# One fused attention and mixture-of-experts kernel: a seed written head by head in the first block, and four steps of the rotary pairs in another order

## The chip, the cores and the metric

The kernel runs on one core of a Trainium2 chip. The metric is the device time of one execution in microseconds (us), as the median of several runs. A change of 0.3% is about 4 us here.

## The reference, cut to what matters

A layer of 2048 tokens with 256 features: latent attention with 16 heads, then a mixture of 16 experts of which each token takes two.

```python
q = (x @ wq).reshape(b, s, H, QH)            # H = 16 heads of 128 + 64
q_nope, q_pe = (q[..., :NOPE], q[..., NOPE:])
kva = x @ wkv_a                               # 64 latent columns + 64 rotary columns
q_pe = _rope(q_pe, cos, sin)
...
scores = jnp.einsum('bhqd,bhkd->bhqk', qs, ks_) * scale
scores = jnp.where(causal, scores, jnp.finfo(scores.dtype).min)
attn = jax.nn.softmax(scores, axis=-1)
out = jnp.einsum('bhqk,bhkd->bhqd', attn, v)
...
x = x + _layernorm(attention(_layernorm(x)))
x = x + _layernorm(experts(_layernorm(x)))
```

## The kernel before, in words

Every engine has its own program in one long block, and all order between engines is by semaphores that only count up. Each engine works strictly in the order in which its program is written.

**Blocks, pairs, tiles, slots.** The 2048 queries are cut into NC = 4 blocks of 512 columns (`qc` = 0 to 3). In each block the 16 heads are done as NP = 8 pairs (`p` = 0 to 7). A pair of block `qc` has KT = 4(qc+1) key tiles of 128 keys (`kt`), so pairs have 4, 8, 12 and 16 tiles. TensorE's `pair` gives each tile three slots: scores of the first head, then `between(3*kt)`; scores of the second head, then `between(3*kt+1)`; the product with the values of two tiles back (`values`, LAG = 2), then `between(3*kt+2)`. So the last two products of a pair stand in the first two tiles of the next. `between` holds work for the pair that comes next.

**Seeds.** Softmax needs the row maximum. It is found one pair ahead: TensorE makes units of raw scores (`max_unit`, L1590), VectorE takes their maxima (`maxima`, L1083, and the last step L1091 into `mrow`), TensorE spreads the maxima of one head over all partitions (`spread`, L1601, into one bank of PSUM), and VectorE copies them to SBUF (`widen`, L1099, `minus_m` in buffer D, semaphore `wide_done`). ScalarE then copies this into the score banks as a seed before the scores are added to it (`seed`, the copy L631 with `ps<-D`, semaphore `seeded`). A seed is two banks, one per head, 2 x 512 columns. There are two sets of score banks (ST_RING = 2), so the seed of tile `kt + 2` is written after the exponential (L738) of tile `kt`. The seeds of the next pair's first two tiles are therefore written in the last two iterations of this pair. TensorE waits for `seeded` once for both heads, ahead of the first head's scores (L1616; L1618 is the causal mask).

**Sums.** GpSimd adds the probability tiles (L545, L552); VectorE reduces the sum of a pair in the next pair (`part_sums`, L1135, at `sum_slot`).

**Rotary pairs.** In blocks 1 and 2 (`Q_IN_LOOP`) the queries of the block after are made inside the pairs. Even pairs make latent parts; odd pairs make rotary parts: at slots 1 and 8 TensorE projects half of the columns into bank BK_M (`project_half`, L1463 to L1465), VectorE turns them in place (`turns`, parts 0 and 1), ScalarE rounds them to 16 bits (`rot_high`, `stg<-ps`, after tiles 1 and 3, semaphore `rot_hi`), and VectorE takes what the rounding left (`turns`, part 4, L1074, semaphore `rot_lo`). Part n of half i is at slot 3 + 7i + n. Bank BK_M is shared: the second projection (slot 8), the spreads and, in pairs 2 to 4, `turn_xn2` and `logits` at slot `late(qc)` = 3*KT - 3 use it too. The first spread of an odd pair waits for the second `rot_lo`; the spread of the second head waits for the widening of the first.

**Output copy.** `values_out` (L631, `C<-ps`) takes the finished output of the pair before from bank BK_O, after tile LAG - 1 = 1, and `o_free` lets TensorE start this pair's own products (`values` with kt = 0, in tile 2).

**Positions that are written as numbers.** `TURN_UNITS` says how many units an odd rotary pair makes in each of its first 12 slots (10 in all), then one per slot; `spread_slots` gives the slots of the two spreads and widenings, for TensorE and VectorE alike.

Of the kernel before, what the change touches and what calls it, by code (L numbers as in the profile page):

```python
# [36 lines left out]
NP = H // 2  # L37
CQ = 512
NC = S // CQ
TC = CQ // P  # L40
# [13 lines left out]
LAG = 2  # L54
ST_RING, MX_RING, P_RING = 2, 2, 4
# [20 lines left out]
def attention_moe(nc, x, wq, wkv_a, wkv_b, wo, kv_scale, gate_w, bias, sh_gate, sh_up, sh_down,  # L76
                  ex_gu, ex_down, c32_d, c16_d, out):
    with ExitStack() as ctx:  # L78
# [3 lines left out]
        def sem(name):  # L82
# [95 lines left out]
        minus_m = D[:, 2048:4096].rearrange("p (r s q) -> p r s q", r=2, s=2)  # L178
# [22 lines left out]
        ps = ctx.enter_context(nc.psum_tensor("ps", [P, 8, 512], F32))  # L201
# [18 lines left out]
        tab_in = [sem(f"tab_in_{g}") for g in range(NC)]  # L220
        q_moved = [sem(f"q_moved_{i}") for i in range(12)]

        mx_ready, mx_free, m_ready, primed, seeded = map(sem, (
            "mx_ready", "mx_free", "m_ready", "primed", "seeded"))
        wide_ready, wide_done = map(sem, ("wide_ready", "wide_done"))
        st_ready, exp_done, pv_done, sum_done, l_done, o_free = map(sem, (
            "st_ready", "exp_done", "pv_done", "sum_done", "l_done", "o_free"))
# [26 lines left out]
        CR_EXP, CR_PV, CR_SUM, CR_MX, CR_L, CR_O, CR = ST_RING, P_RING, P_RING, MX_RING, 2, 1, 2  # L254

        def tiles_of(qc):

            return TC * (qc + 1)

        def units(qc):  # L260

            return 2 * tiles_of(qc)
# [10 lines left out]
        def spread_slots(qc, p):  # L273

            nq = qc + (p == NP - 1)
            first = units(nq) // 2 + 3 - (nq > qc == 0) * 2
            if Q_IN_LOOP(qc):
                first = max(first, 15)
            return first, min(units(nq) + 2, 3 * tiles_of(qc))

        def sum_slot(qc, p):

# [10 lines left out]
        def Q_IN_LOOP(qc):  # L293

            return qc in (1, 2)
# [30 lines left out]
        def first_kt(qc):  # L326
            return sum(NP * tiles_of(q) for q in range(qc))
# [289 lines left out]
        def _(act):  # L617
# [12 lines left out]
            def copy(dst, src, scale=1.0):  # L630
                return nc.scalar.activation(dst, src, ACT.Copy, scale=scale)  # L631
# [49 lines left out]
            def seed(qc, p, kt):  # L681
# [7 lines left out]
                act.wait_ge(exp_done, CR_EXP - ST_RING + first_kt(qc) + p * tiles_of(qc) + kt + 1)  # L689
                copy(ps[:, bk:bk + 2, c0:], minus_m[:, p % 2, :, c0:]).then_inc(seeded, 1)  # L690

            def stage_free(G, slot):

                if G < 2 * NG:
                    if G > 1:
                        act.wait_ge(*moved(G - 2, slot))
                elif slot < 2:
                    act.wait_ge(*moved(G - 1, slot + 2))
                else:
                    act.wait_ge(*moved(G, slot - 2))  # L700
# [22 lines left out]
            def scores_to_probs(qc, p):  # L723
                KT = tiles_of(qc)
                n0 = first_kt(qc) + p * KT
                cuts = (KT // 2, KT - 5)
                G = (qc + 1) * NG + p // 2
                for kt in range(KT):
                    n = n0 + kt
                    c0 = max(kt - TC * qc, 0) * P  # L730
                    act.wait_ge(st_ready, n + 1)

                    act.wait_ge(pv_done, n + 1)
                    act.wait_ge(sum_done, n + 1)
                    if qc == p == 0 and kt in (0, 2):

                        act.wait_ge(rot_lo, 4 * NG - 4 + kt)
                    nc.scalar.activation(Pr[:, kt % P_RING, :, c0:], ps[:, 2 * (kt % ST_RING):2 * (kt % ST_RING) + 2, c0:],  # L738
                                         ACT.Exp, scale=SM_SCALE).then_inc(exp_done, 1)
                    if qc == p == 0 and kt in (0, 1):  # L740
                        rot_high(2 * NG - 1, kt)
                    if Q_IN_LOOP(qc) and p % 2 and kt in (1, 3):
                        rot_high(G, kt // 2)
                    if p < NP - 1 or kt < KT - ST_RING:
                        seed(qc, p, kt + ST_RING)
                    if kt == LAG - 1 and p:
                        values_out(qc, p - 1)
                    if qc == NC - 1 and kt in cuts:
                        cut_expert(p, cuts.index(kt))
                    if Q_IN_LOOP(qc):  # L750
                        if p % 2 == 0 and kt in (0, 3):
                            lat_high(G, kt // 3, BK_M)
                    if qc and p in (2, 3) and kt == KT - 1:
                        xn2_high(qc - 1, p - 2, BK_M)
                    if qc and p == 4 and kt == KT - 1:
                        logits_out(qc - 1, BK_M)
# [144 lines left out]
        def _(dve):  # L901
# [152 lines left out]
            def turns(G, slot):  # L1054

                i, part = (slot - 3) // 7, (slot - 3) % 7
                half = slice(i * CQ // 2, (i + 1) * CQ // 2)
                tab = table_of(G // NG)
                one, two = ps[:, BK_M, 0:CQ // 2], ps[:, BK_M, CQ // 2:]
                if part == 0 and i < 2:  # L1060
                    if i == 0:
                        dve.wait_ge(tab_in[G // NG], 16)
                    dve.wait_ge(qb_ready, 4 * G + 3 + i)
                    V.tensor_tensor(ra, one, tab[:, 0, half], ALU.mult)
                    link(V.tensor_tensor(rc, one, tab[:, 1, half], ALU.mult))
                    link(V.tensor_tensor(one, two, tab[:, 1, half], ALU.mult))
                if part == 1 and i < 2:
                    V.tensor_tensor(one, ra, one, ALU.subtract)
                    link(V.tensor_tensor(two, two, tab[:, 0, half], ALU.mult))
                    V.tensor_tensor(two, rc, two, ALU.add).then_inc(rot_done, 1)  # L1070
                if part == 4 and i < 2:
                    st = stage_of(G, 2 + i)
                    dve.wait_ge(rot_hi, 2 * G + i + 1)
                    V.tensor_tensor(st[:, 1], ps[:, BK_M, :], st[:, 0], ALU.subtract).then_inc(rot_lo, 1)  # L1074
# [383 lines left out]
        def _(pe):  # L1458
# [147 lines left out]
            def scores(qc, p, kt, s):  # L1606

                j = kt - TC * qc
                c0 = max(j, 0) * P
                keys = slice(kt * P, (kt + 1) * P)  # L1610
                bk = 2 * (kt % ST_RING) + s
                qh, ql = (qt(qc, 2 * p + s, w)[:, c0:] for w in range(2))
                if s == 0:
                    pe.wait_ge(seeded, first_kt(qc) + p * tiles_of(qc) + kt + 1)
                for k, v in ((KTh, qh), (KTh, ql), (KTl, qh)):
                    ins = T.matmul(ps[:, bk, c0:], k[:, keys], v, start=False, stop=True, skip_group_check=True)  # L1616
                if j >= 0:
                    ins = T.matmul(ps[:, bk, c0:c0 + P], identb, mask_kq, start=False, stop=True,  # L1618
                                   skip_group_check=True)
                if s:  # L1620
                    ins.then_inc(st_ready, 1)
# [94 lines left out]
            for qc in range(NC):  # L1716
                KT = tiles_of(qc)
# [198 lines left out]
```

## Time and profile before

| | |
|---|---|
| median of 3 runs | 1365.43 us (1362.52 to 1366.48) |
| the profiled execution, its own time | 1358.93 us |
| its span in the trace | 1357.1 us |
| TensorE busy | 1175.3 us, 87% |
| VectorE, ScalarE, GpSimd busy | 820.3, 804.2, 732.4 us (60%, 59%, 54%) |
| mean granted clock of TensorE | 0.959 |
| attention blocks 0 to 3, from the first to the last exponential | 131.3 to 209.6, 244.3 to 440.2, 477.1 to 762.5, 798.5 to 1136.8 us |

Between blocks stand the output projection and the first normalisations; ahead of block 0 the weights and the first queries; after block 3 the experts. A busy share is an average over all of these, so the waits are read pair by pair. The idle time that a timeline row shows is counted from the modelled end of the matmul before it.

### The profile page before, as it was taken

What the parts mean: (1) busy time and instruction counts of PE and PEld (TensorE: products, weight loads), DVE (VectorE), ACT (ScalarE), POOL (GpSimd) and SP (SyncE); (2) the same over time, 40 slices, a digit from 0 to 9 for tenths busy, and PEclk for the clock granted to TensorE, in tenths of its full rate; (3) what the DMA queues carried; (4) which work ended last, traced back from release to release, by engine and by line L of the source; (5) the groups of instructions that cost most, each with busy time, mean ns of one, the idle gap of its engine ahead of it and who ended that gap; (6) DMA issues with size and microseconds to landing.
All of it is one profiled execution on the core that took longest, in us unless ns stands there. A gap on an engine that the chain in (4) does not pass through costs nothing. (4 is left out here: it accounts for less than half of the span.)

```text
span 1357.1 us, 20133 instructions
## 1 busy us (share of the span) xinstructions
PE 1175.3 (87%) x6856; PEld 575.2 (42%) x6861; DVE 820.3 (60%) x1830; ACT 804.2 (59%) x1242; POOL 732.4 (54%) x444
## 2 busy tenths in 40 slices
PE   3988898999999799999999889999999998578720
PEld 2533446434444633333433543333333334467620
DVE  6555666666566756565556775665556524665537
ACT  3634563665665376666666457777777785356632
POOL 0055431455455266656665547877777786235535
PEclk9998999999999999999999899999999998799975
DMA  9046200110001010000010111000000000157754
GB/s 277 30 93 136 68 1 1 47 24 24 17 24 43 14 48 16 16 16 16 16 32 9 31 12 55 24 1 24 24 24 13 12 24 16 55 124 207 183 133 140
DMA packets 63032, 70.28 MB, mean 52 GB/s; under 512 B 10080, under 2 KB 52448, under 8 KB 62816
## 3 DMA queue, kind: packets, MB, share of 16 engines
q1 hardware_dynamic: 56656, 56.26, 15.0%
q0 software_dynamic: 4864, 10.51, 3.6%
q10 hardware_dynamic: 1424, 2.38, 0.7%
q8 instruction: 51, 0.84, 0.3%
q14 instruction: 37, 0.30, 0.1%
HBM read 37.50 MB, written 14.83 MB: 39 GB/s over the span
## 5 line engine op out<-in xcount | busy, mean ns | idle before, releaser
L552 POOL TENSOR_TENSOR D<-D,B 128x1024 f32<-128x1024 f32 (+3 forms) x256 | 513.0, 2004 | 161.4 <-ACT B L738 146.8
L1083 DVE TENSOR_REDUCE mxp<-ps 128x1 f32<-128x512 f32 (+3 forms) x640 | 386.1, 610 | 300.3 <-PE ps L1590 211.4
L738 ACT ACTIVATE B<-ps 128x1024 f32<-128x1024 f32 (+1 forms) x320 | 286.0, 894 | 242.3 <-PE ps L1616 161.0
L1634 PE MATMUL ps<-B,kv 128*64 128x512 f32 (+3 forms) x1280 | 303.0, 553 | 10.8 <-ACT C L631 9.9
L631 ACT ACTIVATE ps<-D 128x1024 f32<-128x1024 f32 (+1 forms) x320 | 287.6, 899 | 27.2 <-DVE D L1099 16.9
L1616 PE MATMUL ps<-A,KTh 128*128 128x512 f16 (+3 forms) x768 | 208.5, 354 | 3.6 <-ACT ps L631 3.6
L545 POOL TENSOR_TENSOR D<-B 128x1024 f32<-128x1024 f32 (+1 forms) x32 | 71.0, 2217 | 209.0 <-ACT B L738 193.1
L1590 PE MATMUL ps<-KTh,A 128*128 128x512 f16 (+3 forms) x384 | 135.8, 356 | 2.9 <-DVE mxp L1083 1.9
L1616 PE MATMUL ps<-A,KTl 128*128 128x512 f16 (+3 forms) x384 | 135.4, 353 | 0.0
L1616 PEld LDWEIGHTS ps<-A,KTh 128*128 128x128 f16 x768 | 63.4, 98 | 101.1 <-issue 54.7
L1634 PEld LDWEIGHTS ps<-B,kv 128*64 128x64 f32 x1280 | 63.9, 135 | 99.4 <-issue 72.9
L1590 PEld LDWEIGHTS ps<-KTh,A 128*128 128x128 f16 x384 | 37.2, 97 | 115.4 <-DVE mxp L1083 74.2
L631 ACT ACTIVATE C<-ps 128x256 f16<-128x256 f32 (+2 forms) x112 | 52.5, 469 | 50.9 <-PE ps L1793 16.6
L571 POOL DMA_INDIRECT B<-xn_rows,tok_i x48 | 45.4, 945 | 50.3 <-PE ps L1793 49.3
L1616 PE MATMUL ps<-WEh,KTh 128*128 128x512 f16 (+3 forms) x256 | 67.2, 346 | 5.5 <-ACT ps L631 5.5
L1616 PE MATMUL ps<-WEl,KTh 128*128 128x512 f16 (+3 forms) x256 | 65.9, 340 | 4.8 <-ACT ps L631 4.8
L582 POOL DMA_INDIRECT token_map<-c,where_i x32 | 32.1, 1003 | 69.8 <-DVE where_i L1257 61.3
L631 ACT ACTIVATE B<-ps 128x256 f32<-128x256 f32 (+2 forms) x148 | 52.1, 358 | 22.8 <-PE ps L1753 13.7
L1099 DVE COPY D<-ps 128x512 f32<-128x512 f32 x64 | 43.9, 687 | 25.6 <-PE ps L1601 25.5
L1463 PE MATMUL ps<-xnTh,WQh 128*128 128x512 f16 (+1 forms) x160 | 55.4, 346 | 3.0 <-DVE WEl L1190 1.7
L1618 PE MATMUL ps<-c 128*128 128x128 bf16 x256 | 56.4, 220 | 0.0
L1593 PE MATMUL ps<-c 128*128 128x128 bf16 x256 | 56.3, 221 | 0.0
(264 smaller groups left out, 1811.5 us busy)
## 6 DMA issues: line engine op xcount, KB each, us to landing
results<-B SPq DMA_DIRECT2D x64, 128.0 KB
xnTl<-in_L_ffn_experts_gate_up SPq DMA_DIRECT2D x16, 256.0 KB, 2.8
A<-in_L_attn_wq SPq DMA_DIRECT2D x4, 768.0 KB, 21.6
B<-in_L_attn_x SPq DMA_DIRECT2D x5, 512.0 KB, 6.0
D<-in_L_attn_wo SPq DMA_DIRECT2D x2, 1024.0 KB, 20.9
A<-C SPq DMA_DIRECT2D x16, 128.0 KB, 2.4
A<-C SPq DMA_DIRECT2D x32, 64.0 KB, 2.0
A<-stg SPq DMA_DIRECT2D x16, 128.0 KB, 2.3
```

What stands on the lines that cost most here:

```text
L545: ins = nc.gpsimd.tensor_tensor(acc[:, :, c0:], Pr[:, 0, :, c0:], Pr[:, 1, :, c0:], ALU.add)
L552: nc.gpsimd.tensor_tensor(acc[:, :, c0:], acc[:, :, c0:], Pr[:, kt % P_RING, :, c0:], ALU.add).then_inc(sum_done, 1)
L571: nc.gpsimd.indirect_dma_start(out=dst, out_offset=None, in_=rows, in_offset=bass.IndirectOffsetOnAxis(ap=index, axis=0)).then_inc(done, 16)
L631: return nc.scalar.activation(dst, src, ACT.Copy, scale=scale)
L738: nc.scalar.activation(Pr[:, kt % P_RING, :, c0:], ps[:, 2 * (kt % ST_RING):2 * (kt % ST_RING) + 2, c0:], ACT.Exp, scale=SM_SCALE).then_in ...
L1083: V.tensor_reduce(mxp[:, s, i4, kc:kc + 1], ps[:, BK_X + j % MX_RING, 0:w], AX.X, ALU.max).then_inc(mx_free, 1)
L1463: T.matmul(dst, ah, bh, start=first, stop=False)
L1590: ins = T.matmul(ps[:, b, 0:w], qt(qc, 2 * p + s, 0)[:, i4 * P:(i4 + 1) * P], KTh[:, kc * CQ:kc * CQ + w], start=True, stop=(kc < qc))
L1593: ins = T.matmul(ps[:, b, w - P:w], identb, mask_qk, start=False, stop=True)
L1616: ins = T.matmul(ps[:, bk, c0:], k[:, keys], v, start=False, stop=True, skip_group_check=True)
L1618: ins = T.matmul(ps[:, bk, c0:c0 + P], identb, mask_kq, start=False, stop=True, skip_group_check=True)
L1634: ins = T.matmul(ps[LORA * s:LORA * (s + 1), BK_O, c0:], kv[:, kt, 0:LORA], Pr[:, kt % P_RING, s, c0:], start=(kt == 0), stop=(kt == KT - 1))
```

## The change

Four edits:

1. In block 0, the seed of the first tile of the next pair is written in two parts, one per head (`seed_head`). The first head's part needs only the first widening and stays after the exponential of tile 2 (of 4); the second head's part comes after the exponential of tile 3, ahead of the seed of the next pair's second tile. TensorE waits for the first part (`head_seeded`) ahead of the first head's scores and for `seeded` ahead of the second head's. Pairs 1 to 7 get their first seed in this way, so seven times.
2. In the odd pairs of blocks 1 and 2 the output copy comes ahead of the first rounding and of the seed after it.
3. In the same pairs the second remainder is taken one slot earlier (slot 13 for 14).
4. In the same pairs the spread and the widening of the second head come two slots later (20 for 18 in block 1, 28 for 26 in block 2; in pair 7 the limit 3*KT gives 24 as before in block 1, and 36 for 34 in block 2).

```diff
-            return first, min(units(nq) + 2, 3 * tiles_of(qc))
+            second = units(nq) + (4 if Q_IN_LOOP(qc) and p % 2 else 2)
+            return first, min(second, 3 * tiles_of(qc))
...
+            def seed_head(p, s):
+
+                act.wait_ge(wide_done, 2 * p + s + 1)
+                act.wait_ge(exp_done, CR_EXP - ST_RING + p * TC + 1)
+                copy(ps[:, s, :], minus_m[:, p % 2, s, :]).then_inc((head_seeded, seeded)[s], 1)
...
-                    if Q_IN_LOOP(qc) and p % 2 and kt in (1, 3):
+                    turning = Q_IN_LOOP(qc) and p % 2
+                    if kt == LAG - 1 and turning:
+                        values_out(qc, p - 1)
+                    if turning and kt in (1, 3):
                         rot_high(G, kt // 2)
-                    if p < NP - 1 or kt < KT - ST_RING:
+                    if qc == 0 and p < NP - 1 and kt >= KT - ST_RING:
+                        seed_head(p + 1, kt - KT + ST_RING)
+                    if (p < NP - 1 or kt < KT - ST_RING) and not (qc == 0 and kt == KT - ST_RING):
                         seed(qc, p, kt + ST_RING)
-                    if kt == LAG - 1 and p:
+                    if kt == LAG - 1 and p and not turning:
                         values_out(qc, p - 1)
...
-                if part == 4 and i < 2:
+                if (i, part) in ((0, 4), (1, 3)):
...
-                if s == 0:
+                by_head = qc == kt == 0 and p
+                if by_head and s == 0:
+                    pe.wait_ge(head_seeded, p)
+                if s == int(bool(by_head)):
                     pe.wait_ge(seeded, first_kt(qc) + p * tiles_of(qc) + kt + 1)
```

ScalarE's program at the end of pair 1 of block 0, before. `B<-ps` is an exponential, `ps<-D` a seed, `C<-ps` the output copy; the first row is the exponential of tile 2:

```order
L738 ACTIVATE B<-ps 128x2x256 [waits sum_done,pv_done,st_ready]
L631 ACTIVATE ps<-D 128x1024 [waits exp_done,wide_done]
L738 ACTIVATE B<-ps 128x2x128 [waits sum_done,pv_done,st_ready]
L631 ACTIVATE ps<-D 128x2x384 [waits exp_done]
L738 ACTIVATE B<-ps 128x1024 [waits sum_done,pv_done,st_ready]
```

The same place in the changed program (its lines are one to fifteen further down):

```order
L745 ACTIVATE B<-ps 128x2x256 [waits sum_done,pv_done,st_ready]
L632 ACTIVATE ps<-D 128x512 [waits exp_done,wide_done]
L745 ACTIVATE B<-ps 128x2x128 [waits sum_done,pv_done,st_ready]
L632 ACTIVATE ps<-D 128x512 [waits exp_done,wide_done]
L632 ACTIVATE ps<-D 128x2x384 [waits exp_done]
L745 ACTIVATE B<-ps 128x1024 [waits sum_done,pv_done,st_ready]
```

The seed of 1024 columns has become two of 512, on either side of the exponential of tile 3.

ScalarE's program in pair 1 of block 1 before, from the exponential of tile 1 (`stg<-ps` is the rounding):

```order
L738 ACTIVATE B<-ps 128x1024 [waits sum_done,pv_done,st_ready]
L631 ACTIVATE stg<-ps 128x512 [waits q_moved_8,rot_done]
L631 ACTIVATE ps<-D 128x1024 [waits exp_done]
L631 ACTIVATE C<-ps 128x512 [waits pv_done]
L738 ACTIVATE B<-ps 128x1024 [waits sum_done,pv_done,st_ready]
```

And in the changed program:

```order
L745 ACTIVATE B<-ps 128x1024 [waits sum_done,pv_done,st_ready]
L632 ACTIVATE C<-ps 128x512 [waits pv_done]
L632 ACTIVATE stg<-ps 128x512 [waits q_moved_8,rot_done]
L632 ACTIVATE ps<-D 128x1024 [waits exp_done]
L745 ACTIVATE B<-ps 128x1024 [waits sum_done,pv_done,st_ready]
```

The output copy has moved from third to first; rounding and seed keep their order.

VectorE's program in the same pair before, from the last step of the second turn. `stg<-ps,stg` is the second remainder, `D<-ps` a widening, `Lp<-D` the part sums:

```order
L1070 TENSOR_TENSOR ps<-WEl,ps 128x256 [waits dve_seq]
L1083 TENSOR_REDUCE mxp<-ps 128x1 [waits mx_ready] x3
L1074 TENSOR_TENSOR stg<-ps,stg 128x512 [waits rot_hi]
L1083 TENSOR_REDUCE mxp<-ps 128x1 [waits mx_ready]
L1099 COPY D<-ps 128x512 [waits wide_ready]
L1083 TENSOR_REDUCE mxp<-ps 128x1 [waits mx_ready] x2
L1091 TENSOR_REDUCE mrow<-mxp 128x4 [waits wide_ready,mx_free]
L1099 COPY D<-ps 128x512 [waits wide_ready]
L1135 TENSOR_REDUCE Lp<-D 128x32 [waits sum_done]
```

And in the changed program:

```order
L1082 TENSOR_TENSOR ps<-WEl,ps 128x256 [waits dve_seq]
L1095 TENSOR_REDUCE mxp<-ps 128x1 [waits mx_ready] x2
L1086 TENSOR_TENSOR stg<-ps,stg 128x512 [waits rot_hi]
L1095 TENSOR_REDUCE mxp<-ps 128x1 [waits mx_ready] x2
L1111 COPY D<-ps 128x512 [waits wide_ready]
L1095 TENSOR_REDUCE mxp<-ps 128x1 [waits mx_ready] x2
L1103 TENSOR_REDUCE mrow<-mxp 128x4 [waits wide_ready,mx_free]
L1147 TENSOR_REDUCE Lp<-D 128x32 [waits sum_done]
L1111 COPY D<-ps 128x512 [waits wide_ready]
```

The remainder now stands ahead of the third unit instead of behind it, and the second widening behind the part sums instead of ahead of them.

## Rows read from the trace of the kernel before

**Rows 1.** Busy time by stretch; columns: stretch and length, PE, PEld, DVE, ACT, POOL, clock, DMA.

```profile
161.04:171.03 9.99, 8.94 (x74) 4.89 (x72) 6.60 (x13) 6.07 (x10) 4.14 (x4) 1.00 0.00 1
244.25:265.19 20.94, 20.94 (x121) 8.85 (x119) 11.80 (x22) 14.61 (x19) 13.22 (x7) 1.00 0.26 76
265.19:291.21 26.02, 23.60 (x147) 10.78 (x146) 17.70 (x36) 15.06 (x19) 13.21 (x7) 1.00 0.08 21
762.49:798.52 36.03, 28.66 (x162) 23.12 (x159) 27.92 (x100) 14.56 (x29) 8.44 (x9) 0.91 0.05 6
1194.00:1306.60 112.60, 87.22 (x739) 71.73 (x739) 61.34 (x211) 71.57 (x247) 46.56 (x49) 1.00 0.68 175
```

**Rows 2.** Waits of TensorE, 131 to 209 us (block 0): total us, times, longest.

```profile
PE ps L1616 <- ACT ps L631: 7.3, 7, 1.1
```

**Rows 3.** Waits of TensorE, 262 to 440 us (block 1).

```profile
PE ps L1634 <- ACT C L631: 4.6, 4, 1.3
PE ps L1601 <- DVE mrow L1091: 2.1, 3, 0.7
PE ps L1601 <- DVE stg L1074: 1.9, 3, 0.6
```

**Rows 4.** Waits of TensorE, 507 to 762 us (block 2).

```profile
PE ps L1634 <- ACT C L631: 4.4, 4, 1.1
...
PE ps L1601 <- DVE stg L1074: 1.5, 3, 0.5
```

**Rows 5.** Timeline of TensorE, block 0, end of pair 4: start, length, instruction.

```profile
177.37 0.87 PE L1634 MATMUL ps<-B,kv 128*64 128x384 f32 x4
179.28 0.61 PE L1616 MATMUL ps<-WEl,KTh 128*128 128x512 f16 x2 [1.05 <-ACT ps L631]
179.73 0.38 PE L1616 MATMUL ps<-WEl,KTl 128*128 128x512 f16 x1
...
180.11 0.60 PE L1616 MATMUL ps<-WEl,KTh 128*128 128x512 f16 x2
```

**Rows 6.** Timeline of ScalarE, the same place.

```profile
178.20 1.03 ACT L631 ACTIVATE ps<-D 128x1024 f32<-128x1024 f32 x1 [2.41 <-DVE D L1099]
179.17 0.37 ACT L738 ACTIVATE B<-ps 128x256 f32<-128x256 f32 x1
```

**Rows 7.** Timeline of VectorE, the same place.

```profile
176.27 0.68 DVE L1099 COPY D<-ps 128x512 f32<-128x512 f32 x1
177.48 0.69 DVE L1099 COPY D<-ps 128x512 f32<-128x512 f32 x1 [0.53 <-PE ps L1601]
```

**Rows 8.** Timeline of TensorE, block 1, pair 1.

```profile
272.81 1.08 PE L1634 MATMUL ps<-B,kv 128*64 128x512 f32 x4 [1.08 <-ACT C L631]
...
282.82 0.40 PE L1601 MATMUL ps<-c,mrow 128*128 128x128 bf16 x4 [0.62 <-DVE stg L1074]
...
286.43 0.38 PE L1601 MATMUL ps<-c,mrow 128*128 128x128 bf16 x4 [0.69 <-DVE mrow L1091]
...
289.49 0.61 PE L1616 MATMUL ps<-A,KTh 128*128 128x512 f16 x2
```

**Rows 9.** Timeline of ScalarE, block 1, pair 1.

```profile
269.17 1.02 ACT L738 ACTIVATE B<-ps 128x1024 f32<-128x1024 f32 x1 [1.91 <-PE ps L1616]
...
270.73 0.60 ACT L631 ACTIVATE stg<-ps 128x512 f16<-128x512 f32 x1 [0.53 <-DVE ps L1070]
...
272.17 0.59 ACT L631 ACTIVATE C<-ps 128x512 f32<-128x512 f32 x1
...
287.93 1.03 ACT L631 ACTIVATE ps<-D 128x1024 f32<-128x1024 f32 x1
```

**Rows 10.** Timeline of VectorE, block 1, pair 1.

```profile
272.38 0.68 DVE L1074 TENSOR_TENSOR stg<-ps,stg 128x512 f16<-128x512 f32 x1
...
286.86 0.69 DVE L1099 COPY D<-ps 128x512 f32<-128x512 f32 x1 [0.57 <-PE ps L1601]
287.46 1.23 DVE L1135 TRANSPOSE_TENSOR_REDUCE Lp<-D 128x32 f32<-128x1024 f32 x1
```

More of the change, by code:

```diff
@@ L221, in attention_moe @@
         q_moved = [sem(f"q_moved_{i}") for i in range(12)]
-        mx_ready, mx_free, m_ready, primed, seeded = map(sem, (
-            "mx_ready", "mx_free", "m_ready", "primed", "seeded"))
+        mx_ready, mx_free, m_ready, primed, seeded, head_seeded = map(sem, (
+            "mx_ready", "mx_free", "m_ready", "primed", "seeded", "head_seeded"))
         wide_ready, wide_done = map(sem, ("wide_ready", "wide_done"))
```

## The prediction, made before the changed kernel ran

> **What bounds the kernel now.** The page comes first: TensorE is busy for 87% of the span and no other engine for more than 60%. That is an average, so the second view is busy time by stretch. In an even pair of block 1 TensorE is busy for all of 20.94 us; in the odd pair behind it 23.60 of 26.02, and in a pair of block 0 8.94 of 9.99 [rows 1]. Inside the attention blocks TensorE is the bound, and what it idles there goes into the end time one for one, since every stage behind starts from what the one before has made. The third view is the waits of TensorE by block. Block 0 has one kind: 7 waits of 1.05 us, for a seed [rows 2]. Blocks 1 and 2 have two kinds that this change touches in both: for ScalarE's output copy (4 each, 4.6 and 4.4 us) and for VectorE's second remainder (3 each, 1.9 and 1.5 us); block 1 has a third, for the last step of the maxima (3, 2.1 us) [rows 3, 4]. All lie in the pairs that the change edits. The fourth view is the timeline at each kind, for what stands behind the wait once it is gone.
>
> **Edit 1, the seed by heads.** VectorE ends the first widening at 176.95 and the second at 178.17 [rows 7]. ScalarE waits 2.41 us for the second, copies both banks from 178.20 for 1.03 us, and TensorE starts the next pair's scores at 179.28 [rows 5, 6]. After the change the first head's copy can start at about 177.0. Its length is that of a copy of 512 columns; the output copies of that size take 0.59 [rows 9]. So it ends by 177.6, the exponential of tile 3 (0.37, [rows 6]) fits in before 178.2, and the second head's copy runs from 178.20 to 178.8. TensorE is free when its product, 0.87 long from 177.37, is issued, at about 178.2 [rows 5]. The first head's scores and what follows them take 0.83 (179.28 to 180.11, [rows 5]), so the second head is wanted at 179.05 and its seed is there 0.2 earlier. The wait goes altogether: 7.3 us for seven pairs. ScalarE's extra cost is 2 x 0.59 - 1.03 = 0.15 us a pair, hidden: the seed of the second tile then ends at about 179.5, and the exponential behind it waits for scores that end at 180. What is late next in such a pair is nothing; TensorE would run without a gap, with VectorE at 6.60 and ScalarE at 6.07 of 8.9 us [rows 1].
>
> The Trainium skill speaks against such a split: VectorE: DVE Perf Modes, the section on the TRN2 errata, has every ScalarE instruction with a source in SBUF pay 224 cycles whatever its size, 0.19 us by the page's clock. The 0.15 of the rows comes near it. By either figure the sum is the same as long as the wait of 2.41 us covers the copy; uncovered it would be 7 x 0.19 = 1.3 us by the page.
>
> **Edit 2, output copy ahead of rounding.** In an odd pair ScalarE ends an exponential at 270.19, idles 0.53 us for VectorE's turn, rounds from 270.73, writes a seed, and only at 272.17 takes the output copy, which ends at 272.76; TensorE's product starts at 272.81 after 1.08 us of idling [rows 8, 9]. With the copy first it runs from 270.2 to 270.8, nearly all of it in the hole of 0.53, so rounding and seed are late by 0.1 us at most, and the exponential of tile 2 is earlier. What the copy reads, the last product of the pair before, was issued about when the exponential of tile 1 started, so it is done. TensorE then goes straight on to its product, the two units and the second projection, which waits for the first remainder. That one runs from 272.38 to 273.06 [rows 10]; it is held there by the unit ahead of it, not by the rounding (which ends at 271.33), so it does not move. The product would end at about 272.7 and the units half a microsecond later, at 273.2: it just clears the remainder. So the whole wait goes, 4.6 + 4.4 = 9.0 us, with 0.2 us at risk in pair 7, where the waits of up to 1.3 are longer than this margin.
>
> **Edit 3, the second remainder one slot earlier.** TensorE stands 0.62 us in block 1 and 0.50 in block 2 for it, at the first spread [rows 3, 4, 8]. Ahead of it VectorE now has one unit fewer, and that unit was itself waited for; the rounding it needs ends more than 0.5 us before. It gains more than the wait, 3.4 us in all. The unit that is pushed behind it costs nothing unless it holds up the unit after next, for which there is a tile's time.
>
> **Edit 4, the second spread two slots later.** The wait of 0.69 us three times (2.1) goes in block 1 [rows 3, 8]. But the next pair's first seed hangs on this widening. Before, the widening started 0.43 after the spread (286.86 for 286.43), the seed ran from 287.93 to 288.96, and TensorE wanted it at 289.49 [rows 8 to 10]. Now TensorE goes on at 285.74, with about 0.45 for the second head's scores (half of the 0.83 above, an estimate) and 1.0 for a product; the spread stands at about 287.2, the widening runs from 287.6 to 288.3 (the part sums, 1.23 long, now ahead of it, have had since 286.3), the seed from 288.3 to 289.35. TensorE would want it at 288.8 and gets it at 289.4. So 0.5 to 0.6 of the 0.69 comes back as a wait for the seed; net 0.1 to 0.2 a pair. In pair 3 of block 1 `turn_xn2` at slot 21 also waits for this widening, with the same end. Block 2 has no such wait and ample room. I take 0.5 us in all; the ends are 2.1, if the seed is not late, and -0.9, if the widening is later still by half a microsecond.
>
> **The sum.** 7.3 + 9.0 + 3.4 + 0.5 = 20.2 us of idle time as the profile counts it. It counts from the modelled end of a matmul, while undisturbed ones start before that end: the row at 179.28 is 0.61 long and the next starts after 0.45 [rows 5]. So a wait is worth 0.05 to 0.16 more than its row shows; for 21 waits I take 0.1 each, 2.1. Together 22.3 us. The profiled span of 1357.1 becomes 1334.8, and its own time of 1358.93 becomes 1336.6. The median of the three runs shown, 1365.43, is 6.5 above the profiled run; less 22.3 it is **1343**. That is 1.6%.
>
> **Rivals.**
> *Second head late.* If ScalarE's second copy or TensorE's second wait is slower than I have it, so that the second head's seed comes as late as the whole seed does now (179.23), TensorE waits 0.2 in each pair: 7 x 0.2 = 1.4 less. If with it edit 2 frees only half of its wait, because the first remainder or a unit is late (the clearance above is 0.1 us), another 4.5 goes. The gain is 16, the time 1349. For it: both margins are thin. Against: every engine there has room.
> *Moved, not removed.* The widening of edit 4 comes so late that odd pairs of block 1 give back 0.3 each and the gaps of edit 3 turn into waits for units: 0.9 + 3.4 + 0.5 less, a gain of 17.5, 1348.
> *Hidden anyway.* The time saved could be waited for later, at a transfer. Against: the expert weights are fetched on signals from the attention itself, and in the stretch between blocks 2 and 3 TensorE is busy for 28.66 of 36.03 [rows 1]. Then 1362 to 1366.
> *Slower.* The one way I see is the clock. All stages shift, and TensorE's granted clock is 0.91 between blocks 2 and 3 and 1.00 in the last dense stretch from 1194 us, where TensorE is busy for 87.22 of 112.60 [rows 1]. If that stretch ran at the lower of the two levels (1.2 for 2.4 GHz) for longer, each such microsecond would cost up to 0.5; it decides from 45 us more of it, and all 112 would make it 1343 + 56 = 1399. Nothing in the attention's rows asks for it, as waits only get shorter. Between blocks the same would cost 1 or 2 us at most, either way.
> The Trainium skill, Perfetto Trace Analysis, section on matmul optimizations, says that the matmul engine scales with its use, so that back-to-back matmuls are to be wanted: by that rule the change is no risk to the clock inside the blocks, and the rows' 1.00 there agrees.
>
> **How the numbers follow.** As worked out 0.70; the two partial cases together 0.22; hidden 0.04; slower 0.02; more than 27 us gained 0.02. The range is 1335 to 1351: below, the full 2.1 of edit 4, waits worth 0.16 more, and a set of runs as fast as half the way to the profiled one; above, the partial cases with 2 us of spread. 0.3% is 4 us, about what a measurement of this kernel can tell. Faster by more than that 0.94, within it 0.04, slower 0.02.
>
> **What would show it.** Right: pairs 1 to 7 of block 0 are 1.1 us shorter (8.9 for 9.98 from exponential to exponential), with no wait of TensorE for a seed; the product with the first values in odd pairs follows its unit without a wait; no wait of a spread for the remainder; in block 1 a new wait of 0.5 for the seed at the end of pairs 1, 3 and 5. Odd pairs of block 1 shorter by about 2.0, of block 2 by 1.8. Block 3 and all behind it unchanged in length. Wrong: a wait for `head_seeded` or for the second head's seed, a wait of the second projection for the first remainder, or a longer stage behind the attention.

## The result, and the profile after

| | before | after |
|---|---|---|
| median (8 runs each, timed side by side) | 1365.27 us | 1334.70 us |
| lowest and highest | 1361.75, 1367.58 | 1332.28, 1336.96 |
| ratio after/before, 95% interval | | 0.9779 [0.9765, 0.9794] |
| the profiled execution: time, span | 1358.93, 1357.1 | 1336.78, 1335.0 |

The change gives 30.6 us (28.1 to 32.1 by the interval). The prediction was 1343, a gain of 22.3, with a range that began at 1335: faster, as forecast, but by more than the forecast, and 0.3 us below the range; a gain of more than 27 us had been given a chance of 0.02. The two profiled executions differ by 22.1, as forecast; the timed runs do not. Most of what follows is about these 8 us.

The page of the changed kernel begins with the busy times:

```profile
PE 1176.4 (88%) x6856; PEld 576.2 (43%) x6861; DVE 818.9 (61%) x1830; ACT 805.4 (60%) x1249; POOL 732.5 (55%) x444
```

TensorE does the same work as before (1175.3 us); what has gone is idle time. Busy time by stretch, with the columns of [rows 1]: pair 3 of block 0, pairs 0 and 1 of block 1, an odd pair of block 2, the stretch between blocks 2 and 3, and the last dense stretch.

```profile
157.59:166.46 8.87, 8.87 (x74) 4.89 (x72) 6.48 (x13) 6.17 (x11) 4.14 (x4) 1.00 0.00 1
236.94:259.20 22.26, 22.26 (x126) 9.39 (x124) 11.96 (x22) 14.77 (x19) 13.22 (x7) 0.98 0.25 71
259.20:283.11 23.91, 23.27 (x147) 10.87 (x146) 17.63 (x36) 15.08 (x20) 13.22 (x7) 1.00 0.09 23
495.92:530.77 34.85, 34.52 (x193) 14.57 (x193) 22.78 (x44) 23.29 (x28) 22.64 (x11) 1.00 0.06 16
742.01:776.21 34.20, 28.04 (x165) 21.10 (x163) 27.09 (x99) 14.50 (x29) 8.54 (x9) 0.96 0.06 6
1173.00:1285.70 112.70, 87.23 (x739) 72.02 (x739) 61.37 (x211) 71.37 (x247) 47.52 (x50) 1.00 0.69 179
```

The pair of block 0 is 8.87 for 9.99, with TensorE busy throughout; the odd pair is 23.91 for 26.02, with 0.64 idle for 2.42 [rows 1]. The last stretch is as long as before. Two rows that no edit touches moved: pair 0 of block 1 is 1.3 longer, with TensorE busy for all of it in both (granted clock 0.98 for 1.00), and the stretch between blocks 2 and 3 is 1.8 shorter (0.96 for 0.91).

The waits of TensorE in blocks 0, 1 and 2 of the changed kernel (total us, times, longest), which answer to [rows 2 to 4]:

```profile
PE ps L1613 <- DVE D L1111: 0.3, 1, 0.3
...
PE ps L1631 <- ACT ps L632: 1.7, 3, 0.6
PE ps L1602 <- DVE mxp L1095: 1.2, 3, 0.5
PE ps L1475 <- DVE WEl L1202: 0.8, 2, 0.6
PE ps L1541 <- DVE D L1111: 0.6, 1, 0.6
...
PE ps L1602 <- DVE mxp L1095: 1.8, 5, 0.7
PE ps L1475 <- DVE WEl L1202: 0.8, 2, 0.5
PE ps L1631 <- ACT ps L632: 0.6, 1, 0.6
```

The output copy (`C`), the remainder (`stg`) and the last step of the maxima (`mrow`) are gone from the list, and so are the seven seed waits of block 0. Block 1 has the seed three times (L1631): 0.60 in pairs 1 and 5, which is new, and 0.46 in pair 7, which it had before too. `turn_xn2` waits once (L1541), in pair 3.

Block 0, end of a pair, on TensorE (compare [rows 5]), ScalarE [rows 6] and VectorE [rows 7]:

```profile
172.80 0.87 PE L1649 MATMUL ps<-B,kv 128*64 128x384 f32 x4
173.60 0.61 PE L1631 MATMUL ps<-WEl,KTh 128*128 128x512 f16 x2
174.42 0.59 PE L1631 MATMUL ps<-WEl,KTh 128*128 128x512 f16 x2
```

```profile
172.41 0.60 ACT L632 ACTIVATE ps<-D 128x512 f32<-128x512 f32 x1 [1.19 <-DVE D L1111]
172.95 0.37 ACT L745 ACTIVATE B<-ps 128x256 f32<-128x256 f32 x1
173.63 1.33 ACT L632 ACTIVATE ps<-D 128x512 f32<-128x512 f32 x2 [0.31 <-DVE D L1111]
```

```profile
171.70 0.68 DVE L1111 COPY D<-ps 128x512 f32<-128x512 f32 x1
172.91 0.69 DVE L1111 COPY D<-ps 128x512 f32<-128x512 f32 x1 [0.53 <-PE ps L1613]
```

The first head's seed starts at 172.41, as soon as its widening ends (171.70 + 0.68), and the exponential of tile 3 follows. TensorE starts the next pair's scores at 173.60, 0.80 after the product was started, with no idle time; the second head's scores follow at 174.42 and find their seed, which ran from 173.63 (the row is the second head's and the next tile's seed together). The copy of 512 columns takes 0.60, the one of 1024 took 1.03.

Block 1, pair 1, on TensorE [rows 8], ScalarE [rows 9] and VectorE [rows 10]:

```profile
265.36 0.39 PE L1602 MATMUL ps<-KTh,A 128*128 128x512 f16 x1
265.68 1.08 PE L1649 MATMUL ps<-B,kv 128*64 128x512 f32 x4
...
279.14 0.40 PE L1613 MATMUL ps<-c,mrow 128*128 128x128 bf16 x4
...
281.38 0.60 PE L1631 MATMUL ps<-A,KTh 128*128 128x512 f16 x2 [0.60 <-ACT ps L632]
```

```profile
264.11 0.59 ACT L632 ACTIVATE C<-ps 128x512 f32<-128x512 f32 x1
264.74 0.60 ACT L632 ACTIVATE stg<-ps 128x512 f16<-128x512 f32 x1
265.24 1.02 ACT L632 ACTIVATE ps<-D 128x1024 f32<-128x1024 f32 x1
...
280.30 1.03 ACT L632 ACTIVATE ps<-D 128x1024 f32<-128x1024 f32 x1 [1.47 <-DVE D L1111]
```

```profile
266.39 0.68 DVE L1086 TENSOR_TENSOR stg<-ps,stg 128x512 f16<-128x512 f32 x1
...
278.27 1.23 DVE L1147 TRANSPOSE_TENSOR_REDUCE Lp<-D 128x32 f32<-128x1024 f32 x1
279.58 0.69 DVE L1111 COPY D<-ps 128x512 f32<-128x512 f32 x1
```

The output copy ends at 264.70, and TensorE's product follows its unit at 265.68 without a wait. The last spread is at 279.14, its widening at 279.58, the seed at 280.30, and TensorE stands 0.60 for it: the wait of 0.69 for the maxima has moved there, as the prediction said.

### The profile page after: what moved, and what is told of

It is laid out like the page before. It is cut to its first block and busy times, and to the rows that moved or that the text cites. A ratio compares the mean times of both kernels' runs of the same rounds, so it can differ in the third digit from the quotient of the medians.

```text
span 1335.0 us, 20147 instructions
## 1 busy us (share of the span) xinstructions
PE 1176.4 (88%) x6856; PEld 576.2 (43%) x6861; DVE 818.9 (61%) x1830; ACT 805.4 (60%) x1249; POOL 732.5 (55%) x444
## 5 line engine op out<-in xcount | busy, mean ns | idle before, releaser
L632 ACT ACTIVATE ps<-D 128x1024 f32<-128x1024 f32 (+3 forms) x327 | 288.2, 883 | 24.9 <-DVE D L1111 15.0
L1631 PE MATMUL ps<-A,KTh 128*128 128x512 f16 (+3 forms) x768 | 209.6, 355 | 4.8 <-ACT ps L632 4.8
L1631 PE MATMUL ps<-A,KTl 128*128 128x512 f16 (+3 forms) x384 | 136.3, 355 | 0.0
L1631 PEld LDWEIGHTS ps<-A,KTh 128*128 128x128 f16 x768 | 63.9, 98 | 101.0 <-issue 52.9
L583 POOL DMA_INDIRECT token_map<-c,where_i x32 | 32.1, 1004 | 69.2 <-DVE where_i L1269 60.7
L1631 PE MATMUL ps<-WEh,KTh 128*128 128x512 f16 (+3 forms) x256 | 66.7, 344 | 2.9 <-ACT ps L632 2.9
L1631 PE MATMUL ps<-WEl,KTh 128*128 128x512 f16 (+3 forms) x256 | 65.8, 340 | 0.6 <-ACT ps L632 0.6
```

## The experiments

Pair lengths below are read from the traces, from a pair's first exponential to the next pair's, in us. They repeat: in two traces of the kernel before all pairs agree to 0.1, but for pair 0 of block 3 (43.09 and 44.37).

**Theory A** is the prediction's own: every wait of TensorE that goes comes off the end time, and the four terms add. The rivals put the 8 us elsewhere: in one edit that is worth more than its waits, or in differences that come without the change. A third, **C**, came out of the first four runs.

### One edit at a time

Each of the four is the kernel before with one edit of the diff above and nothing else. e1_heads:

```diff
+                    if qc == 0 and p < NP - 1 and kt >= KT - ST_RING:
+                        seed_head(p + 1, kt - KT + ST_RING)
+                    if (p < NP - 1 or kt < KT - ST_RING) and not (qc == 0 and kt == KT - ST_RING):
                         seed(qc, p, kt + ST_RING)
```

> The kernel before with edit 1 alone (seed by heads in block 0). Theory A (each edit removes a wait of TensorE that sits on the path, and the terms add): 7.3 to 7.8 us faster, pairs of block 0 8.87 us apart for 9.98, blocks 1 and 2 as before. Theory B (the runs gained 30.6 us where the two profiled spans differ by only 22.1, so one of the edits is worth more in the timed runs than its waits in the trace): whichever edit carries the excess of 8 us shows a ratio of times clearly beyond its waits; if it is this one, about 16 us.

e2_copy_first:

```diff
+                    if kt == LAG - 1 and turning:
+                        values_out(qc, p - 1)
                     if turning and kt in (1, 3):
...
-                    if kt == LAG - 1 and p:
+                    if kt == LAG - 1 and p and not turning:
```

> The kernel before with edit 2 alone (output copy ahead of the rounding in the odd pairs of blocks 1 and 2). Theory A: 1.15 us in each of eight odd pairs, 9.2 us faster, of which pairs 7 give up to 0.2 back to the first remainder. Theory B, if the excess is here: about 17 us.

e3_remainder:

```diff
-                if part == 4 and i < 2:
+                if (i, part) in ((0, 4), (1, 3)):
```

> The kernel before with edit 3 alone (second remainder one slot earlier). Theory A: 0.78 us in three pairs of block 1 and 0.66 in three of block 2, by start-to-start distances of the rows, 4.3 us faster (3.4 by the idle times alone). Theory B, if the excess is here: about 12 us.

e4_spread:

```diff
-            return first, min(units(nq) + 2, 3 * tiles_of(qc))
+            second = units(nq) + (4 if Q_IN_LOOP(qc) and p % 2 else 2)
+            return first, min(second, 3 * tiles_of(qc))
```

> The kernel before with edit 4 alone (second spread two slots later in odd rotary pairs). Theory A: the wait of 0.69 for the maxima goes in three pairs of block 1 and 0.5 to 0.6 of each comes back as a wait for the next pair's seed; 0.5 to 1 us faster, which these rounds can hardly tell from nothing; in the trace a new wait of TensorE for ScalarE's seed at the end of pairs 1 and 5 of block 1 and for the widening in pair 3. Rival: the seed is not late and 2.5 us are gained, without a new wait.

| edit alone | predicted, with its share of the 2.1 | pairs in its trace | timed gain, by the ratio | ratio [95%] |
|---|---|---|---|---|
| 1 | 8.0 | 1.11 x 6, 1.01 in pair 0: 7.7 | 8.0 | 0.9941 [0.9919, 0.9962] |
| 2 | 9.8 | 1.15 x 6, 1.16 x 2: 9.2 | 13.5 | 0.9901 [0.9872, 0.9929] |
| 3 | 4.0 | 0.80 x 3, 0.67 x 3: 4.4 | 5.7 | 0.9958 [0.9939, 0.9977] |
| 4 | 0.5 | 0.18 x 2, 0.09, 0.12 x 3: 0.8 | 4.2 | 0.9969 [0.9945, 0.9993] |

The kernel before had a median of 1363.52 beside them (28 runs). The four ratios multiply to 0.9771, against 0.9779 for the change: the edits do add. In the traces each does what A says; the pairs of the four sum to 22.1 us. But edit 2 gains 4.3 more than its pairs show (its interval, 9.7 to 17.5 us, begins just above their 9.2), and edit 4, whose pairs show 0.8, gains 4.2 (1.0 to 7.5). By theory A's rival, one edit was to carry the whole excess (16 us for edit 1, 17 for edit 2 or 12 for edit 3): only edit 2's interval reaches its figure.

The waits of TensorE in block 1 with edit 4 alone show what it turns into:

```profile
PE ps L1617 <- ACT ps L632: 1.7, 3, 0.6
...
PE ps L1530 <- DVE D L1100: 0.6, 1, 0.6
```

The three waits for `mrow` (2.1) are gone. Two waits of 0.6 for the seed and one of 0.6 by `turn_xn2` stand in their place.

In two of these traces something else showed. Pair 7 of block 1 lasts 25.54 in the trace of the kernel before, 27.16 with edit 1 and 27.08 with edit 3, neither of which touches it; pair 7 of block 2 lasts 38.57 with edit 3, for 36.94. In all three TensorE's granted clock falls inside the pair. Busy time by stretch of both pairs with edit 3 alone (the columns of [rows 1]):

```profile
413.35:440.43 27.08, 24.04 (x137) 10.62 (x137) 18.34 (x38) 13.09 (x17) 12.48 (x6) 0.94 0.07 19
723.68:762.25 38.57, 35.98 (x191) 14.82 (x191) 25.84 (x50) 21.21 (x25) 21.88 (x10) 0.96 0.12 35
```

The same stretch of the kernel before, where it didn't fall:

```profile
414.62:440.16 25.54, 22.50 (x137) 10.22 (x137) 18.35 (x38) 13.09 (x17) 12.49 (x6) 1.00 0.08 22
```

With the same 137 matmuls TensorE is busy for 24.04 where it was 22.50. So **theory C**: the wait of up to 1.3 us for the output copy in pairs 7, behind shorter ones, lets the clock fall in some executions, and edit 2 removes that too.

### Edit 2 in pairs 7 alone, and in the others alone

b_pair7:

```diff
+                    if kt == LAG - 1 and turning and p == NP - 1:
+                        values_out(qc, p - 1)
...
-                    if kt == LAG - 1 and p:
+                    if kt == LAG - 1 and p and not (turning and p == NP - 1):
```

> The kernel before with edit 2 in the two pairs 7 alone (one odd pair in each of blocks 1 and 2). In the traces of edit 1 alone and edit 3 alone pair 7 of block 1 took 27.1 us where it took 25.5 in the trace of before, with TensorE's granted clock at its lower level for a part of it; there TensorE idles three times within 4 us, the longest for the output copy. Theory C (in pair 7 the idling also costs clock in some executions, which the profiled run of before did not show): the 2.3 us of its two waits and most of an excess of 4 us, so 5 to 7 us faster. Theory A (waits only, the excess is scatter of the runs): 2.3 us.

b_not7 is the same with `p < NP - 1` in both places.

> The kernel before with edit 2 in pairs 1, 3 and 5 of blocks 1 and 2 but not in pairs 7. Theory A: six times 1.15, 6.9 us faster; theory C: the same 6.9, with the excess staying behind, so that this and the run with pairs 7 alone add up to the 13 us of edit 2 alone. If the excess came from pairs 1, 3 and 5 instead: 11 us here and 2.3 there.

b_pair7: 1355.11 beside 1360.67 for the kernel before (21 runs), ratio 0.9966 [0.9951, 0.9981], which is 4.6 us [2.6, 6.7]. Its pairs 7 are 24.38 and 35.78. b_not7: 1352.93, 0.9949 [0.9929, 0.9969], 6.9 us [4.2, 9.7]. Its pairs 7 still hold the wait; that of block 1 is 27.18 long, again with the clock down, and that of block 2 is 36.94. So for pairs 1, 3 and 5 the timed gain equals the waits that the rows show (6 x 1.15 = 6.9). For the two pairs 7 it is 4.6 where their shortening is 2.3, just under the interval. The mean granted clock of the timed executions points the same way: 0.9569 in b_pair7 (12 runs), 0.9532 in b_not7 (10) and 0.9541 in the kernel before beside them (21).

### The changed kernel without edit 4, and with its spread one slot earlier

a_no4:

```diff
-            second = units(nq) + (4 if Q_IN_LOOP(qc) and p % 2 else 2)
-            return first, min(second, 3 * tiles_of(qc))
+            return first, min(units(nq) + 2, 3 * tiles_of(qc))
```

> The changed kernel with edit 4 undone (second spread back at slot 18 and 26). Edit 4 alone made pairs 1 and 5 of block 1 0.18 us shorter, pair 3 0.09, and pairs 1, 3, 5 of block 2 0.12 in the trace, 0.8 us in all. Theory A: about 1 us slower than the changed kernel, in the trace pairs of 24.1 for 23.9 us in block 1, the wait of 0.69 for the maxima back and the wait of 0.6 for the seed gone. Rival: edit 4 costs something in the timed runs, and this is the faster one.

a_slot3:

```diff
-            second = units(nq) + (4 if Q_IN_LOOP(qc) and p % 2 else 2)
+            second = units(nq) + (3 if Q_IN_LOOP(qc) and p % 2 else 2)
```

> The changed kernel with the second spread one slot later than before instead of two (slot 19 in block 1, 27 in block 2). The second head's scores (0.45 us) then cover most of the wait for the maxima, and the widening is done 1 us earlier, ahead of the part sums. Theory A: no wait for the next pair's seed and no wait of turn_xn2 for the widening; pairs 1, 3 and 5 of block 1 0.3 us shorter than in the changed kernel (23.6 for 23.9), 0.9 us in all, block 2 unchanged. If instead the seed is late for another reason, the pairs stay at 23.9.

a_no4: 1333.67, ratio to before 0.9815 [0.9789, 0.9840]. Its odd pairs are 24.08, 24.91 and 24.08 in block 1 (23.91, 24.83, 23.91 with edit 4), and 0.11 to 0.12 longer in block 2. So edit 4 is worth 0.76 in the traces. In the times it isn't to be seen: the medians of the two kernels, from different occasions, were 1 us apart in the wrong order. So the 4.2 of e4_spread was probably for the most part the scatter of its runs; no run settles it.

a_slot3: 1334.38, 0.9827 [0.9797, 0.9856] to before. Its block 1 pairs are 23.70, 24.52 and 23.69. On TensorE in pair 1:

```profile
285.50 0.38 PE L1613 MATMUL ps<-c,mrow 128*128 128x128 bf16 x4 [0.30 <-DVE mrow L1103]
...
288.17 0.61 PE L1631 MATMUL ps<-A,KTh 128*128 128x512 f16 x2
```

A wait of 0.30 for the maxima stays and none for the seed comes: 0.73 better than two slots, in the trace alone.

### The stall of pairs 7 put back

after_again is the changed kernel once more, on the same chip as the next three.

> The changed kernel once more, beside the next two on the same chip. Both theories: about 1334 to 1335 us, a ratio of 0.978 to 0.982 to before, pairs 7 of 24.4 and 35.8 us in the trace, and little scatter.

a_stall7 is the changed kernel with edit 2 undone in pairs 7:

```diff
-                    if kt == LAG - 1 and turning:
+                    if kt == LAG - 1 and turning and p < NP - 1:
                         values_out(qc, p - 1)
...
-                    if kt == LAG - 1 and p and not turning:
+                    if kt == LAG - 1 and p and not (turning and p < NP - 1):
```

> The changed kernel with edit 2 undone in the two pairs 7 alone, so that TensorE's waits of 1.3 and 1.1 us for the output copy are back there. Theory A (waits only): 2.3 us slower than the changed kernel, no more scatter. Theory C (the wait in pair 7 also costs clock in part of the executions, about 1.6 us when it does; three of five traces that hold the wait show it in block 1 and one in block 2, none of five without it): 3 to 4 us slower, a lower mean clock, and a pair 7 of about 26 or 27 us in block 1 if the profiled execution is one of them.

after_again: 1333.38 (1331.41 to 1337.01) beside 1363.42, ratio 0.9788 [0.9767, 0.9810]. a_stall7: 1338.99 (1336.78 to 1343.74), 0.9830 [0.9807, 0.9854]. So with the stall it is 5.6 us longer by the medians of 5 runs each, more than either theory gave it, though the lowest of its runs (1336.78) and the highest of the others (1337.01) overlap. Pair 7 of block 1 of a_stall7, whole, and then two stretches in it:

```profile
400.60:427.77 27.17, 24.12 (x137) 10.90 (x137) 18.33 (x38) 13.09 (x17) 12.48 (x6) 0.94 0.08 19
404.00:410.00 6.00, 3.74 (x19) 1.26 (x19) 5.48 (x12) 3.52 (x5) 2.34 (x1) 1.00 0.00 0
410.40:413.60 3.20, 3.20 (x16) 1.95 (x15) 0.56 (x1) 1.07 (x2) 2.34 (x1) 0.50 0.18 45
```

And TensorE's timeline there:

```profile
406.39 0.39 PE L1602 MATMUL ps<-KTh,WEh 128*128 128x512 f16 x1 [0.49 <-DVE mxp L1095]
...
407.85 0.39 PE L1602 MATMUL ps<-KTh,WEh 128*128 128x512 f16 x1 [0.42 <-DVE mxp L1095]
...
409.58 1.28 PE L1649 MATMUL ps<-B,kv 128*64 128x512 f32 x4 [1.34 <-ACT C L632]
...
411.20 0.42 PE L1475 MATMUL ps<-xnTh,WQh 128*128 128x256 f16 x1
```

TensorE idles 0.49, 0.42 and then 1.34 us, busy for 3.74 of 6.00. Then its clock is 0.50, the lower level, in a row of 3.2 us in which it is never idle, and a projection of 256 columns takes 0.42 that takes 0.27 elsewhere. The same pair of after_again:

```profile
398.18:422.56 24.38, 22.61 (x137) 10.14 (x137) 18.35 (x38) 13.09 (x17) 12.49 (x6) 1.00 0.08 21
```

### The best version, and the kernel before once more

a_best has the spread one slot earlier, as a_slot3, and in odd pairs the seed after tile 3 ahead of the second rounding:

```diff
-                    if turning and kt in (1, 3):
-                        rot_high(G, kt // 2)
+                    if turning and kt == 1:
+                        rot_high(G, 0)
...
                         seed(qc, p, kt + ST_RING)
+                    if turning and kt == 3:
+                        rot_high(G, 1)
```

> The changed kernel with two more edits: the second spread one slot later than before instead of two, and, after tile 3 of the odd rotary pairs, the seed ahead of the second rounding instead of behind it. ScalarE idles there 1.0 us in block 1, 1.4 in block 2 and 2.8 to 3.1 in pairs 7 for VectorE's turn, longer than the seed of 0.8 to 1.0 us; the waits of TensorE for that seed in pairs 7 (0.46 and 0.56 us) should go. Theory A: 0.7 us from the spread and 1.2 us from pairs 7, about 2 us faster than the changed kernel. If the rounding comes late by the seed, the first spread of pairs 1, 3 and 5 waits again and half of it is lost.

a_best: 1335.62 (1334.97 to 1337.75), ratio 0.9798 [0.9779, 0.9818]. Its trace shows the seed waits of pairs 7 (0.46 and 0.56) gone, and its pairs are 1.85 us shorter together than the changed kernel's. Its median is 2.2 above after_again's. No gain can be claimed.

before_again is the kernel before, unchanged.

> The kernel before once more, for a second trace. Theory C: pair 7 of block 1 at 27.1 us where the clock falls in it, in about three of five traces; else 25.5 as in the first. All other pairs as in the first trace to 0.1 us, except pair 0 of blocks 0, 1 and 3, which take in what is left of the lower clock from the stage ahead.

It took 1362.42 in its one execution, with a span of 1360.6. Its odd pairs are as in the first trace, its pairs 7 too (25.55 and 36.94, the clock not down). Its span is 3.5 longer all the same. This second pair of traces (before_again, after_again) differs by 31.0 where the first differed by 22.1:

| stretch | first pair of traces | second pair |
|---|---|---|
| start stage | 0.6 | 4.7 |
| block 0 | 7.3 | 6.9 |
| blocks 0 to 1 | -0.6 | 0.8 |
| block 1 | 6.1 | 7.5 |
| blocks 1 to 2 | 0.1 | -0.1 |
| block 2 | 7.0 | 7.0 |
| blocks 2 to 3 | 1.8 | 1.9 |
| block 3 | -1.3 | 0.9 |
| behind it | 1.1 | 1.5 |

The three blocks that the change edits give 20.4 and 21.3, and all of their difference lies in pair 0 of blocks 0 and 1; the other pairs are the same. The rest, which it doesn't edit, gives 1.7 and 9.7.

## Why the prediction was right, and where it was not

**What held.** TensorE's waits inside the blocks were on the path one for one. Start to start, the changed kernel's pairs show:

| | forecast a pair | measured a pair |
|---|---|---|
| block 0 | 1.1 (8.9 for 9.98) | 1.11 (8.87), six times |
| block 1, pairs 1, 3, 5 | about 2.0 | 2.12, 2.03, 2.12 |
| block 2, pairs 1, 3, 5 | 1.8 | 1.93 each |
| pairs 7 | not given | 1.16 each |

With 0.6 in pair 0 of block 0 that is 21.7 us; the forecast was 22.3. That the two traces differ by 22.1 is in part luck: the edited blocks give 20.4 of it, as pair 0 of block 1 is 1.3 longer in one of them, and stretches that nothing edits give 1.7. The pairs of block 0 that got shorter are 0 to 6, where the seed of the pair behind is waited for, and not 1 to 7 as the prediction has it: pair 7 seeds no other and stays at 8.43. What a wait is worth above its row was put at 0.1. It was 0.06 with edit 1 (1.11 for 1.05), 0.07 with edit 2 in six pairs (1.15 for 1.08) and 0.17 to 0.18 with edit 3; the longest wait, 1.34 in pair 7 of block 1, gave only 1.16, the 0.2 that the prediction had at risk there. ScalarE's extra time for the split seed, 2 x 0.60 - 1.03 = 0.17 us a pair, was hidden, by the rows of block 0 above. The prediction had set beside it 0.19 from the Trainium skill, VectorE: DVE Perf Modes, the section on the TRN2 errata; that row of the page is for copies from SBUF to SBUF, and the seed is written to PSUM. The Trainium skill, Perfetto Trace Analysis, section on optimizing scalar and DVE operations, says that where Scalar and Vector aren't saturated but cause bubbles on other engines, breaking up instructions may let work be done sooner; edit 1 alone agrees, with ScalarE about 60% busy and block 0's pairs 1.11 shorter.

**Edit 1, pair 0.** "What is late next in such a pair is nothing" held for six pairs. In pair 0 a spread waits 0.27 for the first widening (L1613), and that pair gave 0.6 (9.16 for 9.78). The widening waits there for GpSimd:

```profile
136.25 0.69 DVE L1111 COPY D<-ps 128x512 f32<-128x512 f32 x1 [0.39 <-POOL C L568]
```

This wait isn't the edit's: b_not7 and e2_copy_first, which don't have edit 1, show it too, with 0.13 and 0.14 on TensorE. It is the one pair of the block whose length moves between traces, 9.78 to 10.26 without edit 1 and 8.77 to 9.67 with it, so what the edit is worth in it is known to some tenths only.

**Edit 3 was too small in the sum:** 3.4 and its share of the 2.1 against 4.4.

**Edit 4 right in mechanism, a little small.** 0.5 was forecast, 0.76 measured: 0.42 in block 1, and 0.34 in block 2, for which the prediction had no term. In pairs 1 and 5 the wait for the seed is 0.60, as said; in pair 3 it was to be at the seed, and it is `turn_xn2` that waits, 0.56. The rivals "second head late" and "moved, not removed" did not come: no wait of the first pairs' scores for their seed in block 0, and the second projection did not wait for the first remainder, which ended at 267.07 for a projection at 267.19, the clearance of 0.1 that was forecast.

**The step that failed: from the profiled sum to the median of the runs.** The prediction took 22.3, which the rows bear, off the median of the kernel before. So it carried the 6.5 us between the profiled execution and that median over to the changed kernel. There the median lies 2.1 below the profiled execution (1334.70 for 1336.78), and the two offsets together are the 8 us. Of the clock the prediction wrote: "Nothing in the attention's rows asks for it, as waits only get shorter." That looked only for a loss. The range doesn't come out of its own terms either: the rest of edit 4 (1.6), 0.06 more for each of 21 waits (1.3) and half of the 6.5 (3.3) take 1343 to 1337, not to 1335. The gain in times was 30.6 and, repeated, 30.0. What is known of the 8 us that are outside the sum:

- *They go with the granted clock.* Each timed execution has its mean granted clock on record. For the kernel before, the mean of it over the executions is 0.9524, 0.9541 and 0.9528 on three occasions (28, 21 and 9 of them); for the changed kernel it is 0.9587 and 0.9578 (10 and 5). The profiled execution of the kernel before stood at 0.959, a clock that only 4 of those 58 reach; that of the changed kernel stood at 0.959 too, as its timed ones do. Among the 28 executions, which take from 1357.96 to 1369.94 us, the time falls as the clock rises (correlation -0.77, 0.82 us for each 0.001); within all the kernels timed here together it is 0.87. At that price, an estimate, the changed kernel's clock is worth 5.5, 4.0 and 4.4 us (its 10 executions against the 28 and the 21, its 5 against the 9 beside them). Without it the means of the times differ by 23.0, 21.0 and 24.8, beside the 21.7 of the pairs. The price is an average: the second pair of traces differs by 31.0 at 0.958 and 0.960, and 4.7 of that lie in the start stage, where the clock is 0.93 in before_again and 0.96 in after_again.
- *Pairs 7 are a part of it.* Of 14 traces, 7 hold the long wait there (before, before_again, e1, e3, e4, b_not7, a_stall7). In 4 of them the clock falls in pair 7 of block 1, at 1.6 us each, and in one in pair 7 of block 2. In the 7 without the wait it falls in neither, in 14 pairs; if the wait made no difference, 5 falls would all lie on that side about one time in fifty (2002 of 98280 ways to place them). That is some 4/7 x 1.6 + 1/7 x 1.6 = 1.1 us an execution, beside the 2.3 that the wait itself costs. Both timed comparisons point the same way and to more (4.6 [2.6, 6.7], and 5.6). In the first the clock (0.9569 for 0.9541) is worth 2.4 at the price above, which with 2.3 makes up the 4.6; in the second it is worth only 0.7 of the 5.6 (0.9570 for 0.9578). C's mechanism is seen in the traces; its size in the times is not settled.
- *Why the changed kernel keeps its clock better elsewhere stays open.* In no trace does the clock fall in a pair other than pair 0 and pair 7 of a block. Otherwise it falls where the change does nothing, in the start stage, between the blocks and behind them, at other places from one execution to the next. Whether the changed kernel's fewer waits are the reason, or only its different timing, was not tried, and no edit separates them. The kernel before had medians of 1365.3, 1363.5, 1360.7 and 1363.4 on four occasions, so 1 or 2 us of the 8 may be chance.

**The rivals.** "Hidden anyway" and "slower" are out: the last dense stretch kept its length (112.70 for 112.60) and its clock of 1.00.

## What to carry to other kernels

Where one engine is busy without a gap in the undisturbed stretches, each wait of it in the others may be priced by start-to-start distances, and the prices add; here they did to some 0.1 us a pair, in a change of four edits, but for the first pair of a block. When a wait moves between two engines in a ring, as edit 4's from the maxima to the seed, look for the slot between: one slot earlier halved the wait in the trace. A wait that goes may give back clock too, and a single trace may have been taken at a clock that the timed runs seldom reach: compare the two before a sum from a trace is taken off a median, and leave room on the side of the gain as well.

## What the hardware showed that was not expected

A cluster of short waits can go with a fall of TensorE's clock. In pair 7 of block 1 it idled 0.49, 0.42 and 1.34 us, none of them long, and in 4 of 7 executions the granted clock stood at 0.50 in the unbroken work right behind (3.2 us in the row of a_stall7), 1.6 us lost. In the other three the same waits stand with the clock at 1.00 throughout. Where that last wait was taken out, in the 14 pairs 7 of 7 executions, it never fell.
